# Adjacency counts with a quarter of the low one-hots gathered by GpSimd, and the dense rows of the attention layers made ahead of their rounds

## What was changed

In the counts, every fourth group of low one-hots from group 12 on (17 of 77) is no longer compared by VectorE: GpSimd gathers each of its eight 128x128 pieces by an indirect transfer from a unit matrix in DRAM, with the edges' low parts as row numbers, into a ring of three groups. The input `h` is made by ScalarE, in one pass for each tile, ahead of its evictions. GpSimd's other work is put between its gathers. Two small buffers now lie in the space of `less`. In the dense attention all stages are made ahead of the rounds, the last two of them after the transposes of the maxima; the first rounds hold fillers (`keep_busy`, matmuls whose results nobody reads) in their place.

```diff
@@ -82,6 +82,8 @@
 LRING = 3
+GRING = 3
+GATHERED = tuple(range(12, -(-BSTEPS // LS), 4))
 SRING = 8
@@ -853,11 +855,16 @@
             "brought", "under", "summed", "ended", "moved", "degree"))
+        drawn_low = self.sb("count_drawn_low", [P, GRING, LS, P], F16, st)
+        low_ids = self.sb("count_low_ids", [P, len(GATHERED), LS], I32, st)
+        unit_rows = self.dram("unit_rows", [P, P], F16)
+        unit_kept = nc.alloc_semaphore("counts_unit_kept")
+        low_in = [nc.alloc_semaphore(f"counts_low_in{b}") for b in range(GRING)]
         rounds = NT // DG
...
         w0, w0_in = first_w
-        norm_rows, norm_t = self.dram("norm_rows", [NT, P]), self.sb("norm_t", [NT, P], F32, st)
-        by_feature = self.sb("first_t", [P, 4 * P], F32, st)
+        norm_rows, norm_t = self.dram("norm_rows", [NT, P]), less[0:NT].rearrange("p t n -> p (t n)").bitcast(F32)[:, 4 * P:5 * P]
+        by_feature = less[:].rearrange("p t n -> p (t n)").bitcast(F32)[:, 0:4 * P]
         shaped, hw_made, hw_taken, rounded, norm_kept, norm_in = (nc.alloc_semaphore("first_" + n) for n in (
@@ -872,6 +879,7 @@
         assert max(hw_at) + behind < BSTEPS and max(fold_at) + behind < BSTEPS
+        ready_by = lambda j: -(-(j - 16) // (LS * 4)) * 4 + 12
         with nc.Block() as block:
@@ -879,24 +887,49 @@
                                          ).then_inc(brought, 16)
-                for t in range(NT):
-                    inst = e.tensor_scalar(h[:, t, :], self.x[:, t, :], scale[:, t:t + 1], shift[:, t:t + 1], ALU.mult, ALU.add)
-                inst.then_inc(shaped, 1)
-                e.wait_ge(shaped, 1)
-                e.tensor_scalar(h[:], h[:], 0.0, None, ALU.max).then_inc(shaped, 1)
-                for l in range(LAYERS):
+                def lay_fold(l):
                     e.wait_ge(kept, 4 * l + 4)
                     e.dma_start(self.folded_rows[l], folded[:, l % 2, :, :].rearrange("p m w -> p (m w)")).then_inc(laid[l % 2], 16)
-                e.wait_ge(hw_taken, 1)
-                e.dma_start(norm_rows, norm_t[:]).then_inc(norm_kept, 16)
-                e.wait_ge(norm_kept, 16)
-                e.dma_start(norms[:], norm_rows.rearrange("t p -> (t p)").partition_broadcast(P)).then_inc(norm_in, 16)
-                for n in range(1, 14, 2):
+                def round_own(n):
                     at = slice(group(n)[0], group(n)[-1] + 1)
...
                     e.tensor_tensor(parts[:, at, 1, :], own[:, at, :], parts[:, at, 0, :], ALU.subtract)
+                def draw_lows(i):
+                    if i >= GRING:
+                        e.wait_ge(made, LS * (GATHERED[i - GRING] + 1))
+                    for k in range(LS):
+                        e.indirect_dma_start(out=drawn_low[:, i % GRING, k, :], out_offset=None, in_=unit_rows,
+                                             in_offset=bass.IndirectOffsetOnAxis(ap=low_ids[:, i, k:k + 1], axis=0)
+                                             ).then_inc(low_in[i % GRING], 16)
+                fold_by = {ready_by(fold_at_step + behind): l for l, fold_at_step in
+                           ((n // 4, j) for j, n in fold_at.items() if n % 4 == 3)}
+                norm_by = ready_by(norm_at + behind)
+                round_by = {ready_by(j + behind): n for j, n in hw_at.items() if n % 2}
+                last_rounds = [n for by, n in round_by.items() if by > GATHERED[-1]]
+                e.wait_ge(shaped, 1)
+                e.wait_ge(unit_kept, 16)
+                for i, m in enumerate(GATHERED):
+                    if m in fold_by:
+                        lay_fold(fold_by[m])
+                    if m == norm_by:
+                        e.wait_ge(hw_taken, 1)
+                        e.dma_start(norm_rows, norm_t[:]).then_inc(norm_kept, 16)
+                    if m == norm_by + 4:
+                        e.wait_ge(norm_kept, 16)
+                        e.dma_start(norms[:], norm_rows.rearrange("t p -> (t p)").partition_broadcast(P)).then_inc(norm_in, 16)
+                    if m in round_by:
+                        round_own(round_by[m])
+                    draw_lows(i)
+                for n in last_rounds:
+                    round_own(n)
                 e.wait_ge(norm_in, 16)
@@ -954,7 +987,7 @@
                         e.wait_ge(made, j - HRING + 1)
-                    if j % LS == 4 and j + 4 < BSTEPS:
+                    if j % LS == 4 and j + 4 < BSTEPS and j // LS + 1 not in GATHERED:
                         lows(j // LS + 1)
@@ -1032,15 +1065,27 @@
                         mm.then_inc(hw_made, 1)
+                    m, k = divmod(j, LS)
+                    if m in GATHERED:
+                        i = GATHERED.index(m)
+                        if k == 0:
+                            e.wait_ge(low_in[i % GRING], 16 * LS * (i // GRING + 1))
+                        ones_at = drawn_low[:, i % GRING, k, :]
+                    else:
+                        ones_at = low[:, m % LRING, :, k]
                     e.wait_ge(hots, j + 1)
...
                         e.wait_ge(freed, need[min(j + 1, BSTEPS - 1) % RL] & MASK)
-                    e.matmul(flat[:, bass.ds(at[j % RL], ROW)], low[:, j // LS % LRING, :, j % LS], hot[:, j % HRING, :],
+                    e.matmul(flat[:, bass.ds(at[j % RL], ROW)], ones_at, hot[:, j % HRING, :],
                              start=False, stop=False, skip_group_check=True).then_inc(made, 1)
...
                 regs = [e.alloc_register(self.name("until_reg")) for _ in range(WL)]
+                e.copy(low_ids[:], lowt[:].rearrange("p (m k) -> p m k", k=LS)[:, GATHERED[0]:GATHERED[-1] + 1:4, :]).then_inc(shaped, 1)
+                for t in range(NT):
+                    inst = e.activation(h[:, t, :], self.x[:, t, :], ACT.Relu, scale=scale[:, t:t + 1], bias=shift[:, t:t + 1])
+                inst.then_inc(shaped, 1)
                 e.wait_ge(blank, 1)
@@ -1060,6 +1105,8 @@
             def _(e):
+                e.wait_ge(hots, 1)
+                e.dma_start(unit_rows, ident_h[:]).then_inc(unit_kept, 16)
                 for w in range(NW):
@@ -2390,12 +2437,10 @@
         ng = len(group)
-        stages = [("rows", 0, h) for h in range(heads)] + [("own", n, 0) for n in range(ng)]
-        early = len(stages)
-        stages += [("rows", u, h) for u in range(1, nu) for h in range(heads)]
-        bank_of = lambda m: m % 4 if m < early else 2 + m % 2
-        in_round = lambda g: early + g - 1 if 1 <= g <= len(stages) - early else None
-        by_group = lambda m, n: ps[:, bank_of(m), 0:each * (group[n][1] - group[n][0])].rearrange("p (t w) -> p t w", w=each)
+        stages = ([("rows", 0, h) for h in range(heads)] + [("own", n, 0) for n in range(ng)] +
+                  [("rows", u, h) for h in range(heads) for u in range(1, nu)])
+        after_turn = 2
+        by_group = lambda m, n: ps[:, m % 4, 0:each * (group[n][1] - group[n][0])].rearrange("p (t w) -> p t w", w=each)
         span_cols = lambda u: cols[:, u % ring] if u else adj_0
@@ -2592,6 +2637,8 @@
                     settle(0, n)
+                e.wait_ge(staged, len(stages))
+                e.memset(y[:, NT - 1, :], 0.0)
                 done = total
@@ -2601,9 +2648,6 @@
                             settle(settled[g - due[n]], n)
-                    if g == NT - 1:
-                        e.wait_ge(staged, len(stages))
-                        e.memset(y[:, NT - 1, :], 0.0)
                     if g % NT == 2 and g > NT:
@@ -2617,7 +2661,7 @@
                     if hi == 0:
-                        e.wait_ge(copied, len(stages) if u else early)
+                        e.wait_ge(copied, len(stages))
                     if g == 0:
@@ -2655,9 +2699,7 @@
                 e.activation(above[:, 2, 0:1], self.ones[:, 0:1], ACT.Exp)
-                def take(m):
-                    kind, n, h = stages[m]
+                for m, (kind, n, h) in enumerate(stages):
                     e.wait_ge(staged, m + 1)
@@ -2667,10 +2709,7 @@
                         lo, up = span[n]
-                        e.copy(ad_rows[:, h, lo:up], ps[:, bank_of(m), 0:up - lo]).then_inc(copied, 1)
-                for m in range(early):
-                    take(m)
+                        e.copy(ad_rows[:, h, lo:up], ps[:, m % 4, 0:up - lo]).then_inc(copied, 1)
                 relu(0)
@@ -2678,8 +2717,6 @@
                     exp(g)
-                    if in_round(g):
-                        take(in_round(g))
                     if g - 2 in rows_at:
@@ -2736,14 +2773,14 @@
                     if m >= 4:
-                        e.wait_ge(copied, m - 3 if m < early else max(early, m - 1))
+                        e.wait_ge(copied, m - 3)
                     if kind == "own":
...
                         lo, up = span[n]
-                        mm = e.matmul(ps[:, bank_of(m), 0:up - lo], wide_d[:, h, :], ht[0:kdim, lo:up], start=True, stop=True)
```

(15 more changed lines are left out.)

## The computation

```python
h = relu(_layernorm(x)); x = x + _L0_gnn_ref(h, ...)  # GCN: xw[src] * dinv[src] * dinv[dst] summed by dst, batch norm
h = relu(_layernorm(x)); x = x + _L1_gnn_ref(h, ...)  # GCN, then attention with two heads
h = relu(_layernorm(x)); x = x + _L2_gnn_ref(h, ...)  # five gated steps (GRU), then an MLP
h = relu(_layernorm(x)); x = x + _L3_gnn_ref(h, ...)  # attention with eight heads, then with one
...
# attention of one head
e = a_src[src] + a_dst[dst]; e = where(e > 0, e, 0.2 * e)
ex = exp(e - segment_max(e, dst)[dst]); alpha = ex / segment_sum(ex, dst)[dst]
out = segment_sum(h[src] * alpha[:, None], dst)
```

## Baseline

| | |
|---|---|
| median of 3 runs | 3213.08 us (3209.32 to 3216.53) |
| the profiled execution | 3208.24 us, its span 3206.4 us |
| TensorE busy (matmul) | 2854.1 us (89%) |
| VectorE busy | 1878.6 us (59%) |
| ScalarE busy | 1370.7 us (43%) |
| GpSimd busy | 903.7 us (28%) |
| mean granted TensorE clock | 0.948 |

### Its profile

How to read it: one execution, slowest core, us unless ns; L and a number is a source line. 1 busy time by engine, 2 the same in 40 slices (tenths; PEclk the granted TensorE clock), 3 DMA queues, 4 the chain that set the end, 5 groups by cost and what they waited for, 6 DMA issues and landing times. The chain is left out here.

```text
span 3206.4 us, 46887 instructions
## 1 busy us (share of the span) xinstructions
PE 2854.1 (89%) x16126; PEld 2214.0 (69%) x16126; DVE 1878.6 (59%) x4881; ACT 1370.7 (43%) x2657; POOL 903.7 (28%) x715
## 2 busy tenths in 40 slices
PE   5777887999997999999999999999976888776997
PEld 3445785677775768887887887787544877764775
DVE  8998757999987551121113112211366888866994
ACT  3574133899996321111112111111144444433996
POOL 6210061000000643222231332232137777750000
PEclk9999998999998999999999999999985999986999
DMA  5333452011100633121121221220125222214100
GB/s 165 135 116 131 191 210 123 1 42 42 47 1 5 240 125 113 62 98 72 62 98 45 89 98 62 98 93 36 48 51 119 55 58 61 40 20 174 42 37 21
DMA packets 92915, 266.60 MB, mean 83 GB/s; under 512 B 22096, under 2 KB 72999, under 8 KB 82983
## 3 DMA queue, kind: packets, MB, share of 16 engines
q1 hardware_dynamic: 78095, 238.98, 20.3%
q0 software_dynamic: 14592, 24.62, 3.7%
HBM read 232.25 MB, written 31.29 MB: 82 GB/s over the span
## 5 line engine op out<-in xcount | busy, mean ns | idle before, releaser
L3432 PE MATMUL psum<-gate_stream,parts 128*128 128x384 f32 (+1 forms) x3600 | 668.9, 344 | 7.6 <-ACT x L3472 4.4
L3432 PEld LDWEIGHTS psum<-gate_stream,parts 128*128 128x128 f32 x3600 | 631.3, 189 | 24.7 <-ACT x L3472 6.0
L3537 POOL CAST gate_stream<-gate_adj 128x1920 fp32r<-128x1920 f16 (+1 forms) x200 | 371.2, 1863 | 839.0 <-PE psum L3432 827.8
L2731 PE MATMUL psum<-gat_h,gat_pair 128*128 128x129 f32 (+1 forms) x3750 | 541.7, 290 | 13.0 <-DVE gat_pair L2531 11.3
L2731 PEld LDWEIGHTS psum<-gat_h,gat_pair 128*128 128x128 f32 (+1 forms) x3750 | 457.7, 191 | 129.1 <-DVE gat_pair L2531 61.8
L3571 DVE SCALAR_TENSOR_TENSOR gate_work<-psum,bhh,gate_work 128x384 f32<-128x384 f32 (+1 forms) x80 | 50.1, 626 | 777.7 <-PE psum L3379 761.8
L1844 POOL DMA_INDIRECT edge_rows<-edge_table,src_idx x368 | 367.8, 999 | 170.3 <-issue 110.7
L2531 DVE SCALAR_TENSOR_TENSOR gat_pair<-gat_above,gat_adj 128x512 f32<-128x512 f32 (+3 forms) x475 | 304.8, 642 | 81.8 <-ACT gat_above L2635 43.2
L2626 ACT ACTIVATE psum<-gat_ad_rows,gat_as 128x512 f32<-128x512 f32 (+3 forms) x525 | 335.1, 638 | 34.4 <-issue 18.1
L2635 ACT ACTIVATE gat_above<-psum,gat_as 128x512 f32<-128x512 f32 (+3 forms) x525 | 324.4, 618 | 26.1 <-PE psum L2719 24.6
L2484 DVE SCALAR_TENSOR_TENSOR gat_acc<-gat_adj,gat_q,gat_acc 128x512 f32<-128x512 f16 (+3 forms) x449 | 309.1, 698 | 0.0
(11 more groups left out here) (532 smaller groups left out, 3923.3 us busy)
## 6 DMA issues: line engine op xcount, KB each, us to landing
gate_adj<-adj SPq DMA_DIRECT2D x35, 2400.0 KB, 8.3
gat_adj<-adj SPq DMA_DIRECT2D x8, 3200.0 KB, 16.1
gcn_adj<-adj SPq DMA_DIRECT2D x10, 2400.0 KB, 8.2
adj<-count_stage SPq DMA_DIRECT2D x196, 100.0 KB, 1.6
edge_place_wide<-row_scratch SPq DMA_DIRECT2D x110, 128.0 KB
gate_adj<-adj SPq DMA_DIRECT2D x5, 2800.0 KB, 9.0
gcn_adj<-adj SPq DMA_DIRECT2D x2, 3200.0 KB, 10.7
edge_rows<-edge_table,src_idx POOLq DMA_INDIRECT x368
```

Source lines behind the costliest of these rows:

```text
L2731: mm = e.matmul(ps[0:p, b, a:a + D + 1], pair[:, g % 2, i * P:i * P + p], h1[:, hi, h, :], start=hi == 0 and i % 3 == 0, stop=hi == NT - 1 ...
L3432: mm = e.matmul(ps[:, f, 0:hi - lo], parts[:, t, m, f, :], stream[:, (NGG * i + t // GG) % GR, 0:windows(i), t % GG * W:(t % GG + 1) * W], ...
L3537: e.tensor_copy(stream[:, n % GR, 0:windows(i), :], cols[:, i % 2, 0:windows(i), g * GW:(g + 1) * GW]).then_inc(widened, 1)
```

## On the chip

Run time stayed within half a per cent, down by 0.31%.

| | before | after |
|---|---|---|
| median of 17 runs, us | 3213.8 (3204.59 to 3219.47) | 3202.59 (3193.75 to 3212.19) |
| profiled execution / its span, us | 3208.24 / 3206.4 | 3202.27 / 3200.5 |
| VectorE busy, us | 1878.6 | 1867.0 |
| GpSimd busy, us | 903.7 | 1020.3 |
| TensorE busy, us | 2854.1 | 2865.8 |

The ratio is 0.9969, with a 95% interval of 0.9958 to 0.9981: the kernel is about 10 us faster.

What follows compares the result with a forecast made beforehand. VectorE was taken to pace the counts stage, with TensorE close behind. Counts 10.5, one-head rounds 6 and two-head rounds 1 sum to 17.5 us off 3213, giving 3195.5 us, between 3184 and 3207.

Steps and rivals of the forecast that it cites:

- The pass of GpSimd over h holds VectorE: Counts: GpSimd's 8.42 us maximum over h holds up one VectorE one-hot; with both passes on ScalarE, about 8 us go.
- 17 low groups fewer are worth 7 us: Counts: 17 of 77 low groups leave VectorE, 10 us of its work; counted as 7, TensorE's pace being close behind.
- ScalarE's late start: Start of the counts: ScalarE is held some 6 us before its first eviction, mostly hidden by PSUM and the ring, +1.5 us.
- The first gathered group: Counts: its eight gathers end near 82 us, while its step 96 is due near 77: +3 us.
- GpSimd has just enough time: Counts: 136 gathers plus 17 us of other GpSimd work end at 259 to 279 us, before the stage's end near 285.
- The one-head rounds: One-head attention: six dense rows move ahead, five fillers (1.27 us in all) replace them in a round; about 6 us less.
- The two-head rounds: Two-head attention: VectorE was nearly full and ten rows ahead of the turn overrun their gap a little; 1 us less.
- The way to slower: Counts: gathers of 1.6 us or more end past 305 us, counts wait every fourth group; about 3222 us, slower 0.06.

## Afterwards

### Why the prediction was right on the total and wrong on where it comes from

The forecast was 3195.5 us (3184 to 3207), 17.5 us less; measured are 3202.59 us and about 10 us less. That the total lies in the range is luck: two wrong terms have opposite signs. The counts were to give 10.5 us and gave nothing (from the start of VectorE's first one-hot to that of its last they took 256.3 us before and 258.2 after); the attention rounds were to give 7 and gave 15. A time given below for a range of steps runs from the start of the first of these one-hots to the start of the last, in one profiled execution; two kernels with the same code for the counts differed by 1.3 us in all.

The main cause of the gain: the dense rows of the attention layers made ahead of their rounds. With that part of the change alone, and the counts as before, the kernel took 3198.81 us, 13.5 us less than before (ratio 0.9958, 0.9941 to 0.9974).

**The pass of GpSimd over h holds VectorE, 8 us: right.** Seven one-hots took 9.89 us beside GpSimd's 8.42 us pass, and 1.71 us once the pass was gone. With h on ScalarE and no gathers, steps 96 to 128 went from 26.3 to 16.0 us; about 8 of these 10 are the hold, the others are mostly a wait of VectorE for node rows in the kernel before, 1.55 us.

By the Trainium skill, SBUF — State Buffer, section "Who interferes with whom", a two-port operation of VectorE and GpSimd share one pair of ports, and whoever issues first blocks the other for the whole instruction; it counts `tensor_scalar`, which makes the one-hots, among the operations that can take that form. The 8.36 us that one one-hot of 0.31 us took in the trace of before agree.

**17 low groups fewer are worth 7 us: wrong, and the largest miss.** The step took VectorE as the engine that sets the pace, "TensorE's own pace is close behind". It was too close. With the groups left out of the loop altogether, made by nobody, the counts took 251.4 us against 251.9 with VectorE making all of them. Behind step 128, where 16 of the 17 groups lie, it was 191.0 us against 192.0 to 193.5 in the four kernels in which VectorE made all groups and nothing was gathered beside it: 1.0 to 2.5 us, not 7. A round of 32 steps stayed at 12.5 us while VectorE was busy for 11.8 us of it (80.17 of 85 us). Most of the saving became idle time of VectorE. VectorE was about 98% busy between 200 and 285 us (83.5 of 85), and that is not the same as being the only limit.

**What was added to the counts.** ScalarE's late start was put at 6 us and mostly hidden, +1.5. Its 25 passes took 9.73 us (0.39 each), the first eviction moved from 39.07 to 45.33 us, and steps 0 to 96 grew by 4.7. With one pass behind every third of ScalarE's windows they were back at 36.5 us (37.0 before). The first gathered group was put at +3; TensorE waited 5.0 us for it, and the stretch is 4.8 us longer than without gathers (20.8 against 16.0).

**The gathers themselves were given no price for VectorE: the term that is missing.** In one place of a round, eight one-hots beside GpSimd's gathers take 2.24 us, not 1.95. Over all of steps 320 to 608 VectorE's one-hots and low groups kept it busy for 106.1 us with the 58 gathers of that stretch, and for 100.4 us when SyncE brought the pieces: 5.7 us, about the 5.4 us that the nine low groups gone from there are worth at 0.6 us each. With the gathers issued but unused, steps 320 to 608 took 115.2 us against 111.9 without them, and 113.9 against 111.9 with the groups left out in place of gathered. With pieces of the same size brought by SyncE's direct transfers, eight one-hots took 1.94 us. So it is GpSimd's own work at a gather and not the bytes that arrive; which part of that work is open, as a direct transfer from GpSimd was not tried. The Trainium skill, DMA: Bandwidth & Descriptors, section "SWDGE vs HWDGE vs iDMA", says that GpSimd builds the descriptors of its transfers in software and writes them to SBUF, and that those of SyncE's transfers are made by dedicated hardware; the pair of runs agrees. The rows before the change held this already: eight one-hots took 2.23 us while GpSimd gathered node rows (41.55 us) and seven 1.71 once it had stopped (99.63 us).

**GpSimd has just enough time: right.** The 136 gathers were to end with the rest between 259 and 279 us. They ran from 70.83 to 278.6 us, the late end of that range, and TensorE waited for only one group, the first.

Summed for the counts: +4.7 (late ScalarE), -10.3 (pass over h gone, with the node rows' wait), +4.8 (first gathered group), +2.7 (steps 128 to 608: the holds, less what the groups were worth) = +1.9 (256.3 to 258.2). The terms are differences of measured stretches, so their sum must come out. A loss of 1.9 us is hardly above the 1.3 us between profiles of the same counts code; that the predicted 10.5 us are missing is far above it.

**The one-head rounds, 6 us: right in kind, a little small.** Measured 7.9 us, the same with the rounds' part alone. The rounds won 10 (13.5 us for seven rounds, 23.5 before) and the start lost 2.1. While the clock was low, a dense row of 2.07 us in a round was replaced by five fillers of about 1.25. The clock came back earlier too: its mean from 2930 to 2960 us was 0.50 before (1.2 GHz, the lower level) and 0.72 after, and the fillers took 0.72 us from 2947 us on. Of the 10 us, 2.5 were won in three rounds that ran at the lower level in both kernels (8.2 and 5.8 us). How much of the rest is the clock's was not measured alone.

**The two-head rounds, 1 us: wrong, measured 7.4.** The step read "VectorE was nearly full, and ten rows ahead of the turn overrun their gap". Neither held. Before, VectorE waited nine times for ScalarE in the 50 rounds of the first span, each time for no more than 1.8 us, but for 7.2 us in sum; after, it waited twice, 1.3 us in sum, and its first products follow each 1.93 us. The clock did not do it: its mean from 546 to 570 us was 0.89 before and 0.64 after. The ten rows took 8.21 us of TensorE and ended with the running maxima: from the layer's setup to the first product it is 28.9 us, 29.8 before. Waits of 0.2 to 1.8 us in some of the rounds must be added up before an engine is called full.

**The way to slower** (gathers of 1.6 us or more that make the counts wait at every group) did not occur: a gather took 0.95 us at the median (1.06 in the mean, 2.27 at the most), with 0.30 us to the next.

Open: what sets the 12.5 us of a round when VectorE's work is less. The waits name TensorE's issue (42.1 us of 85), its waits for one-hots (11.7) and for banks (5.1), and none was changed alone.

### What to carry to other kernels

Work of an engine that is 98% busy in a stage can still be worth little: leave it out in one run before moving it at a cost, for here 17 low groups made by nobody saved at most 2.5 us where 7 were expected. Work given to GpSimd was paid for by VectorE's 16-bit one-hots here, both when it was one long pass (8.42 us, which held a 0.31 us one-hot throughout) and when it was gathers (some 0.1 us each); direct transfers from SyncE were free of that. Work put ahead of a pipeline costs what the buffers do not hide (4.7 of 9.7 us here), and cost nothing that could be seen when it was spread where the engine waits (36.5 us for that stretch, 37.0 before); and work moved out of short rounds into a stretch where its engines idle gave 15 us.

### What the runs showed of the hardware that was not expected

An indirect gather of GpSimd (128 rows of 256 bytes) lengthens the 16-bit one-hots of VectorE that run beside it: in one place 2.24 us for eight against 1.95. Over steps 320 to 608 it is some 0.1 us of VectorE for each gather (5.7 us for 58 gathers against SyncE's transfers, 5.3 us for 62 unused gathers against none).

A GpSimd pass with two inputs (`own` less its rounded part) holds VectorE too. Before, such a pass of 1.40 us (251.29 us) fell on a low group, which took 1.75 us instead of 0.68; after, one of 1.27 us (253.32 us) fell on a one-hot, which took 1.42 us instead of 0.31.

A store in GpSimd's queue waits in order behind its gathers: with VectorE making all groups and the gathers issued as well, one such store was issued behind 24 of them, at 105.25 us, and VectorE waited 6.4 us for it.

ScalarE needed 0.39 us for each 128x128 pass in fp32 with a scale and a bias from SBUF.
